# Attention inside a four-part layer: which turn, projection or output product stands behind which block of scores, and how the layer norm's statistics are dealt out

## The edit

Events are now placed by the part's own number, with a table for each of the four quads, in place of a list of eight parts that all quads shared. The first turn of heads moves from part 1 to part 0 (behind it, `times_v` of the quad before), the outputs of the first quad from parts 8 and 10 to 6 and 9, those of the second from 6 and 8 to 4 and 9. The last projection of the fourth quad moves from part 10 to part 11. VectorE's statistics for the layer norm, in two of the four quads, are issued one `bn_stats` behind each of four blocks and the `bn_aggr` behind a fifth; before, all stood together. GpSimd's layout has the same places in every quad. No work is added or taken away.

```diff
-    X_SLOTS = (1, 2, 3, 4, 6, 8, 9, 10)
     TIMES_V_SLOTS = {2: 0, 3: 1, 4: 2, 5: 3, 7: 4, 8: 5, 10: 6, 11: 7}
     EVACUATE_AT = (7, 1)
-    LAY_OUT_AT, LAY_OUT_BEHIND_X_AT = (6.3, 7.6, 10.2, 12.2), (8.2, 8.4, 11.2, 11.4)
-    PREPARE_AT, PIECES = 6, 2
+    LAY_OUT_AT, PIECES = (6.3, 7.6, 10.2, 12.2), 2
+    MEASURE_AT, MOMENTS_AT = (2.6, 4.1, 5.6, 7.1), 8.6
...
-        heads = [] if first and q == 0 else [(0, "heads", 0), (3 if q == 1 else 2, "heads", 1)]
-        finish = [] if first else {0: [(4, "turn", 0), (5, "out", 0), (6, "turn", 1), (7, "out", 1)],
-                                   1: [(1, "turn", 2), (2, "turn", 3), (4, "out", 2), (5, "out", 3)]}.get(q, [])
-        project = {0: [(1, 6), (3, 7)], 1: [(6, 0), (7, 1)], 2: [(1, 2), (3, 3), (4, 4), (5, 5), (6, 6), (7, 7)],
-                   3: [(1, 0), (3, 1), (4, 2), (5, 3), (6, 4), (7, 5)]}[q] if (more2 if q == 3 else more) else []
-        return [(BLOCK * X_SLOTS[n] / 2, kind, which)
-                for n, kind, which in sorted(heads + finish + [(n, "project", j) for n, j in project])]
+        heads = [] if first and q == 0 else [(0, "heads", 0), (3 if q in (1, 3) else 2, "heads", 1)]
+        finish = [] if first else {0: [(3, "turn", 0), (6, "out", 0), (7, "turn", 1), (9, "out", 1)],
+                                   1: [(1, "turn", 2), (2, "turn", 3), (4, "out", 2), (9, "out", 3)]}.get(q, [])
+        project = {0: [(1, 6), (4, 7)], 1: [(6, 0), (7, 1)], 2: [(1, 2), (4, 3), (6, 4), (7, 5), (9, 6), (10, 7)],
+                   3: [(1, 0), (2, 1), (4, 2), (6, 3), (9, 4), (11, 5)]}[q] if (more2 if q == 3 else more) else []
+        return [(BLOCK * part / 2, kind, which)
+                for part, kind, which in sorted(heads + finish + [(part, "project", j) for part, j in project])]
...
-                                tasks += [((LAY_OUT_BEHIND_X_AT if q == 3 else LAY_OUT_AT)[PIECES * side + e],
+                                tasks += [(LAY_OUT_AT[PIECES * side + e],
...
-                def prepare(hb, s, turn):
-                    if not isinstance(hb, int) or hb > 0:
-
-                        dve.wait_ge(moments_done, hb)
-                    dve.wait_ge(x_loaded[s], 16 * turn + 16)
-                    for t in range(TT):
-                        last = v.bn_stats(stats[:, t, :], xt[s][:, t, :])
-                    last.then_inc(stats_done, 1)
+                def measure(hb, s, turn, t):
+                    if t == 0:
+                        if not isinstance(hb, int) or hb > 0:
+                            dve.wait_ge(moments_done, hb)
+                        dve.wait_ge(x_loaded[s], 16 * turn + 16)
+                    last = v.bn_stats(stats[:, t, :], xt[s][:, t, :])
+                    if t == TT - 1:
+                        last.then_inc(stats_done, 1)
+
+                def take_moments(hb):
                     if not isinstance(hb, int) or hb > 0:
 
                         dve.wait_ge(xn_ready, hb)
...
                     for t in range(TT):
                         last = v.bn_aggr(moments[:, t, :], stats[:, t, :])
                     last.then_inc(moments_done, 1)
+
+                def prepare(hb, s, turn):
+                    for t in range(TT):
+                        measure(hb, s, turn, t)
+                    take_moments(hb)
...
-                        tasks += [(PREPARE_AT, lambda: prepare(*((2 * b + 3, 1, b + 1), None, (2 * b + 4, 0, b + 2))[q]))]
+                        hb, s, turn = ((2 * b + 3, 1, b + 1), None, (2 * b + 4, 0, b + 2))[q]
+                        tasks += [(MEASURE_AT[t], lambda t=t: measure(hb, s, turn, t)) for t in range(TT)]
+                        tasks += [(MOMENTS_AT, lambda: take_moments(hb))]
```

## What the kernel has to compute

```python
x = x + ssm(layernorm(x))
x = x + ffn(layernorm(x))
x = x + attention(layernorm(x))
x = x + ffn(layernorm(x))

def attention(x, Wqkv, bqkv, Wproj, bproj):       # 16 heads, hd = 16
    q, k, v = split(x @ Wqkv + bqkv)
    att = einsum('bhtd,bhsd->bhts', q, k) / sqrt(hd)
    att = softmax(where(causal, att, -inf))
    y = att @ v
    return y @ Wproj + bproj
```

## Baseline

| | |
|---|---|
| median of 3 runs | 3845.2 us (3845.01 to 3856.73) |
| the profiled execution | 3849.37 us, span 3847.2 us |
| TensorE clock, mean | 0.98 of full speed |
| TensorE busy | 3613.1 us, 94% |
| VectorE busy | 2966.7 us, 77% |
| ScalarE busy | 2201.2 us, 57% |
| GpSimd busy | 1663.2 us, 43% |
| maxima by `tensor_tensor_reduce` (L1726) | 952.9 us, 2048 of 517 ns |
| exponentials (L1849) | 1226.5 us, 2304 of 602 ns |

### One profiled run, no edit

The page is one execution under the profiler, slowest core; times in us unless marked ns, Lnnn a source line. Parts: engine busy times, 40 slices in busy tenths (PEclk is TensorE's granted clock), DMA queues, the critical chain, the costliest instruction groups (busy, mean ns, idle before and its releaser), DMA issues. The chain is left out here.

```text
span 3847.2 us, 76026 instructions
## 1 busy us (share of the span) xinstructions
PE 3613.1 (94%) x25550; PEld 2358.8 (61%) x25550; DVE 2966.7 (77%) x9275; ACT 2201.2 (57%) x4151; POOL 1663.2 (43%) x2027
## 2 busy tenths in 40 slices
PE   6998999999599999999999999999999998999997
PEld 5887666666455555555555555555555555666664
DVE  8998667666588888888888878888888894576675
ACT  1110565665256666666666666666666675665654
POOL 2332132232536556465655656555555521222323
PEclk9999999999689999999999999999999998999999
DMA  2333111111787787778778767887877752111211
GB/s 73 98 99 111 47 55 62 61 56 34 145 110 127 103 126 122 116 115 120 123 107 129 122 111 110 126 123 108 123 127 111 103 69 73 45 53 58 66 45 44
DMA packets 694290, 361.16 MB, mean 94 GB/s; under 512 B 297904, under 2 KB 660912, under 8 KB 693936
## 3 DMA queue, kind: packets, MB, share of 16 engines
q1 hardware_dynamic: 693936, 356.62, 51.9%
HBM read 204.49 MB, written 150.99 MB: 92 GB/s over the span
## 5 line engine op out<-in xcount | busy, mean ns | idle before, releaser
L1849 ACT ACTIVATE att_probs<-att_s 128x512 f32<-128x512 f32 x2304 | 1226.5, 602 | 531.7 <-PE att_s L1988 308.9
L1726 DVE CUSTOM_DVE_ANT_0 att_s<-att_s,att_above 128x384 f32<-128x384 f32 (+3 forms) x2048 | 952.9, 517 | 196.0 <-PE att_s L1968 187.9
L1968 PE MATMUL att_s<-att_ks,att_qs 48*128 48x512 f32 (+3 forms) x3072 | 945.9, 404 | 7.9 <-DVE att_maxima L1729 4.0
L1988 PE MATMUL att_s<-att_qs,att_ks 49*128 49x512 f32 (+3 forms) x3072 | 893.8, 378 | 41.3 <-DVE att_maxima L1726 22.4
L1988 PEld LDWEIGHTS att_s<-att_qs,att_ks 49*128 49x128 f32 x3072 | 488.6, 186 | 515.4 <-issue 299.5
L1729 DVE TENSOR_REDUCE att_maxima<-att_s 128x1 f32<-128x512 f32 x1024 | 662.7, 682 | 101.2 <-PE att_s L1968 95.3
L2016 PE MATMUL att_o_ps<-att_probs,att_vs 128*32 128x512 f32 (+3 forms) x6144 | 618.4, 496 | 8.3 <-ACT att_probs L1849 5.6
L1968 PEld LDWEIGHTS att_s<-att_ks,att_qs 48*128 48x128 f32 x3072 | 482.9, 188 | 23.7 <-DVE att_maxima L1726 9.0
L1097 PE MATMUL ffn_h2p<-ffn_h,ffn_w 128*128 128x512 f32 x768 | 365.7, 599 | 3.0 <-ACT ffn_h L968 0.9
L1938 PE MATMUL att_s<-att_mask,att_places 64*128 64x128 bf16 (+1 forms) x2560 | 330.2, 212 | 0.0
L1726 DVE DVE_READ_ACCUMULATOR2_ANT att_maxima<- 128x1 f32 x2048 | 290.3, 142 | 0.0
(11 more groups left out here) (292 smaller groups left out, 6303.4 us busy)
## 6 DMA issues: line engine op xcount, KB each, us to landing
att_staged<-qk_scratch SPq DMA_DIRECT2D x768, 128.0 KB, 7.5
qk_scratch<-att_parts SPq DMA_DIRECT2D x128, 512.0 KB, 3.1
ffn_x<-x SPq DMA_DIRECT2D x64, 512.0 KB, 5.2
ssm_x<-in_L_attn_a_x_dram SPq DMA_DIRECT2D x32, 512.0 KB, 3.7
x<-ssm_y SPq DMA_DIRECT2D x32, 512.0 KB, 3.0
x<-ffn_y SPq DMA_DIRECT2D x32, 512.0 KB, 2.9
att_x<-x SPq DMA_DIRECT2D x32, 512.0 KB, 7.6
v_scratch<-att_v_tok SPq DMA_DIRECT2D x32, 512.0 KB, 3.0
```

What stands on the lines that cost most here:

```text
L1726: last = v.tensor_tensor_reduce(scores, scores, above[:, CH - w:CH], 1.0, -3.0e38, ALU.add, ALU.max, to)
L1849: a(probs[u % PROBS][2 * g + p][:, 0:n], bank[:, 0:n], ACT.Exp).then_inc(exp_done, 1)
L1968: last = mm(bank[:, col:col + w], rows_of(qs[buf], g, KROWS, p, BT * blk, BT * (blk + 1)), rows_of(ks[buf], g, KROWS, p, t0, t1), start=k ...
L1988: last = mm(bank[:, col:col + w], rows_of(ks[buf], g, SHIFT + 1, p, BT * j, BT * (j + 1)), rows_of(qs[buf], g, SHIFT + 1, p, t0, t1), star ...
```

## Timing with the edit

The kernel now needs 1.6% less time.

The changed kernel takes 3782.4 us (median of 4 runs, 3775.0 to 3785.3) against 3845.1 us before: 62.7 us less. The ratio of the runs is 0.9839, with a 95% interval of 0.9815 to 0.9863. The forecast was 3789 us.

What follows compares the result with a forecast made beforehand. TensorE sets the end in attention, its score blocks stretched by waits for VectorE. Gains of 42, 19 and some 10 us less 15 us for the residual make 56 us net: 3789 us, range 3758 to 3838.

Steps and rivals of the forecast that it cites:

- Part 2's block: TensorE's score block of part 2 loses some 0.9 us; 0.65 us regained in each of 64 quads, 42 us.
- both reasons that it named: Heads' 0.6 us no longer meet 0.65 us more VectorE work in a short part; part 1 gets projection or turn.
- The statistics: VectorE's 1.40 us piece ahead of part 5's block, spread over five blocks: 0.6 us in about 31 quads, 19 us.
- The residual: Output product moved to part 6 and loads held up some 3 us: a loss of 1 us in 15 batches, 15 us.
- The remaining moves: Outputs that stand alone in their parts of attention: a gain of some 10 us.
- The way to the other side: Residual 3 us later, VectorE stands still; 6 us a batch, 90 us, against at most 65 gained: 3870 us; slower 0.09.

Runs made afterwards that it cites:

- The table alone: The changed kernel with the layer norm's statistics back in one piece at their earlier place (step 6): 3801.7 us, ratio 0.9869 to the kernel before.

## Afterwards

### Why the prediction was right, and where its sum was mis-sized

The main cause of the 62.7 us is that a short gap between blocks of scores was filled with work that suits it. Between blocks of three pairs of score banks, twelve blocks to a quad, TensorE does other work; a block and the work behind it are a part, counted from 0. TensorE may be only about one block ahead of VectorE, which needs about 2.1 us for the maxima of three banks (952.9 + 662.7 us for 768 blocks, on the page of the kernel before). Before, part 1 held nothing but a turn of heads of 0.66 us, which also gives VectorE a division to do, and the block behind it lasted 2.2 us; behind longer work it lasts 1.14 us. Moving two events of a quad by one part each, the heads' turn into part 0 and the event of part 2 into part 1, gave 41 us by itself (ratio 0.9894), and part 2's block to 1.14 or 1.66 us. The rest of the 62.7 us is the layer norm's statistics dealt out (some 16 us) and the other moves, less a new wait for the residual.

- **Part 2's block.** The forecast took 0.65 us in each of 64 quads, 42 us. The two moves alone gave 41 us: part 2's block fell by 0.78 us in the mean, and some came back in later parts. Right in size, and both reasons that it named hold, about half each. Where a turn of 0.66 us without work for VectorE replaces the heads' turn (second and fourth quad) the block falls to 1.66 us, so taking the heads' work to part 0 is worth 0.5 to 0.6 us of this block; where a projection of 1.7 us replaces it (first and third) it falls to 1.14 us, so the longer work is worth another 0.5 us. The first alone does not pay: with the heads' turn moved and part 1 left empty the kernel was 23 us slower than before (ratio 1.0059). The blocks of parts 1 and 2 and the turn then took no less in sum, and TensorE's clock fell to half in eleven places of twelve batches, which by an estimate from the executions' clocks is some 14 of the 23 us.
- **The statistics.** The forecast took 0.6 us in 31 quads, 19 us. The statistics stand in 29 quads of the loop (two in each of 14 batches, one in another), so its own size makes 17 us. With them alone dealt out the kernel before fell by 0.43%, some 16 us; put back into one piece in the changed kernel they cost 19 us by the medians (3801.7 against 3782.4 us), 12 us by the two ratios. Part 5's block fell from 1.90 to 1.30 us, in each case by the 0.6 us forecast, and the rest, as forecast, holds a wait for ScalarE of 0.4 us.
- **The residual.** The forecast said that the output product, moved from part 8 to part 6, would come too early for it, and that the last projection, moved to part 11, would hold up the queue's loads by some 3 us. Both happened: over twelve batches the product starts 5.5 us earlier after the quad's start (17.9 against 23.4 us) and the bias 2.6 us later (20.0 against 17.4 us). Its size, 1 us in each of 15 batches, was too small: this is the step that was mis-sized. Issuing the residual's loads ahead of the twelve stack loads took the wait away, and 2.07 us a batch with it (the mean of twelve batches in one execution of each; by the whole kernels 16 us by the medians and 24 us by the ratios). Of the 2.07 us, 1.43 us stood in part 7's block of the first quad. Most of the rest stood behind it, where the forecast had nothing: in five of twelve batches TensorE's clock fell to half just after that wait, and a turn and a product took 1.3 us longer. In the seven other batches the first quad was only 1.1 us longer than with the loads first, in these five 3.1 us. The same order of loads in the kernel before changed nothing (ratio 1.0001), so the wait is new with the change.
- **The remaining moves** were put at 10 us, without working. By difference they gave more. The table alone took 132.70 us a batch, the two moved events alone 132.74 us, though the table alone carries the wait for the residual as well; if that costs there what it costs in the changed kernel, the other moves gained 2 us a batch. From the gain of the whole change (3.71 us a batch), less the two moves (2.66) and the statistics (1.54), with the 2.07 us added, they gained 1.6 us. No run did them by themselves; this is worked out, not shown.
- **The sum.** 42 + 19 + 10 - 15 = 56 us against 62.7. Its last two terms were both too small and nearly cancelled, which is luck: the total is nearer than its parts.
- **The way to the other side** had its first half come true: the residual came 2.6 us later and VectorE stood still for it, up to 3.0 us. But a batch paid 2 us for it and not 6, so it stayed well below the gain.

### What to carry to other kernels

Where two engines are coupled through a few banks, read the length of each block from the work around it and not the busy shares, over many repetitions: one batch here showed the residual 0.7 us later, twelve showed 2.6 us. Give every gap between blocks a piece of side work long enough for the slower engine. A short piece that stands in a wait is nearly free, and moving it away without a replacement gained nothing and made this kernel 0.6% slower. When a consumer is moved earlier, follow its inputs back to the queue that brings them: here two loads issued ahead of twelve others gave another 16 to 24 us. Look at the clock of a stretch before a difference is put down to waits alone.

### What the runs showed of the hardware

Two loads of 256 KB each (the residual), issued on the same queue behind twelve loads of 128 KB, were ready for GpSimd 17.4 us after the quad's start in the kernel before and 20.0 us in the changed one; issued ahead of them, after 3.7 and 6.4 us. Some 6.4 us of the difference is that SyncE needs that long to issue the twelve. The rest is the way itself: in the changed kernel, from the first issue at 9.0 us to the bias at 20.0 us are about 11 us, with the loads first from 2.2 to 6.4 us about 4 us. The Trainium skill (DMA: Bandwidth & Descriptors, Queues, rings and completion order) says that each DMA engine takes the descriptors of a queue in their ring's order. The trace agrees: the two loads that were needed soon took 7 us longer behind the twelve that were not, while the DMA engines were busy 77 to 79% of the time.

TensorE's granted clock fell to half (0.50, 1.2 GHz) after stretches in which it waited. In twelve batches of attention this happened not once in the kernel before or in the changed kernel with the residual's loads first, five times in the changed kernel, each time next to the wait for the residual, and eleven times in the kernel with part 1 left empty. The other kernels had two or three each: two with the two events moved, three with the table alone (two of them next to the wait for the residual), two in the kernel before with the residual's loads first, and none with the statistics alone. A turn then took 1.11 us in place of 0.66, a product with v 1.94 in place of 1.07. That the waits are what made the clock fall is read from where the spells stand; no run changed the clock alone.
